# Three layer norms, the row stores and the first weight split put inside the attention pipelines, two steps behind each block, and two shared experts made one

**Trace summary.** How to read it: one execution, slowest core, us unless ns; L and a number is a source line. 1 busy time by engine, 2 the same in 40 slices (tenths; PEclk the granted TensorE clock), 3 DMA queues, 4 the chain that set the end, 5 groups by cost and what they waited for, 6 DMA issues and landing times.

```text
span 1613.3 us, 33599 instructions
## 1 busy us (share of the span) xinstructions
PE 1361.5 (84%) x11888; PEld 1076.4 (67%) x11888; DVE 888.0 (55%) x2095; ACT 585.6 (36%) x1227; POOL 642.9 (40%) x863
## 2 busy tenths in 40 slices
PE   5999839979999999679799999289989998878950
PEld 3666518967777777568799999266656765756840
DVE  3777564337787777755212122577745554684423
ACT  2444355414444444452122221044534443423410
POOL 5334143036665443300133332167842331507526
PEclk9999958979999999689899999599979998697995
DMA  5000000010000000201499896400000000106964
GB/s 195 2 1 0 2 27 26 1 43 14 15 10 2 2 1 1 79 14 40 179 326 334 324 330 223 156 2 1 15 10 12 14 7 11 63 1 206 386 188 143
DMA packets 46708, 137.39 MB, mean 85 GB/s; under 512 B 6445, under 2 KB 29118, under 8 KB 40448
## 3 DMA queue, kind: packets, MB, share of 16 engines
q1 hardware_dynamic: 32288, 110.05, 19.4%
q0 software_dynamic: 7536, 19.67, 3.8%
q10 hardware_dynamic: 6768, 6.16, 1.1%
HBM read 119.21 MB, written 17.56 MB: 85 GB/s over the span
## 4 chain that ended last, share of the span: by engine, by line
PE 61%; DVE 12%; issue 8%; POOL 7%; DMA 6%; ACT 4%; DVEq 1%; SPq 0%; POOLq 0%; ACTq 0%
PE ps L1023 9%; PE ps L1142 9%; PE ps L888 8%; PE ps L841 7%; PE ps L1154 4%; PE ps L936 4%; PE ps L914 4%; PE ps L905 3%; DMA row_in<-rows_of,from_u 3%; PE ps L808 2%; PE ps L832 2%; PE ps L943 2%; PE ps L829 2%; PE ps L867 2%; POOL y_back L652 2%
## 5 line engine op out<-in xcount | busy, mean ns | idle before, releaser
L1560 DVE TENSOR_REDUCE negmax<-ps 128x8 f32<-128x1024 f32 x128 | 156.4, 1222 | 106.9 <-PE ps L841 106.6
L1214 ACT ACTIVATE probsT_all<-ps 128x1024 f32<-128x1024 f32 x128 | 131.1, 1025 | 223.4 <-PE ps L841 223.4
L1142 PE MATMUL ps<-hT,w_tile 128*128 128x128 f32 x1624 | 199.5, 278 | 7.1 <-DMA w_tile<-in_w_f 6.4
L1142 PEld LDWEIGHTS ps<-hT,w_tile 128*128 128x128 f32 x1624 | 191.0, 194 | 9.5 <-DMA w_tile<-in_w_f 7.7
L660 POOL TENSOR_SCALAR eps_sum<-mv 128x1 f32<-128x1 f32 x112 | 24.8, 222 | 325.0 <-DVE mv L1499 303.9
L841 PE MATMUL ps<-qe,kf 32*128 32x256 f32 x1280 | 149.8, 380 | 0.0
L841 PE MATMUL ps<-ke,qf 32*128 32x256 f32 x1024 | 145.7, 403 | 0.0
L606 POOL DMA_INDIRECT row_in<-rows_of,from_u x86 | 82.8, 963 | 140.1 <-DVE to_u L1917 88.0
L1207 ACT ACTIVATE hT<-ps,vecs 128x128 f32<-128x128 f32 x206 | 70.1, 392 | 165.8 <-PE ps L1127 130.3
L936 PE MATMUL ps<-probsT_all,va 128*32 128x128 f32 x2560 | 104.4, 281 | 9.0 <-ACT probsT_all L1214 4.2
L841 PEld LDWEIGHTS ps<-qe,kf 32*128 32x128 f32 x1280 | 108.5, 185 | 4.3 <-issue 2.5
(11 more groups left out here) (262 smaller groups left out, 3207.3 us busy)
## 6 DMA issues: line engine op xcount, KB each, us to landing
w_tile<-in_w_f SPq DMA_DIRECT2D x39, 1536.0 KB, 8.7
w_tile<-in_w_f SPq DMA_DIRECT2D x47, 385.0 KB, 5.8
back_of<-w_odd ACTq DMA_DIRECT2D x47, 128.0 KB, 5.8
ctxT<-in_ctxT SPq DMA_DIRECT2D x32, 128.0 KB, 2.0
rows_of<-row_of SPq DMA_DIRECT2D x8, 512.0 KB, 3.8
y_back<-back_of SPq DMA_DIRECT2D x8, 512.0 KB, 4.9
w_even<-in_w_att SPq DMA_DIRECT2D x3, 1024.0 KB, 7.8
w_raw<-in_w_f SPq DMA_DIRECT2D x2, 1026.0 KB, 5.2
```

The costliest lines, as they stand in the source:

```text
L1142: last = mm(ps[:, 2 * which + at.two, fc * P:(fc + 1) * P], w[:, col:col + P], rowT[:, at.two, c, :], start=c == 0, stop=c == KC - 1)
L1214: nc.scalar.activation(half_of(probsT_all, half), ps[:, 2:4].rearrange("p b n -> p (b n)"), ACT.Exp, scale=HD ** -0.5).then_inc(S["probs"], 1)
L1560: nc.vector.tensor_reduce(m, ps[:, 0:2].rearrange("p b (h k) -> p (b h) k", h=HB), AX.X, ALU.max, negate=True).then_inc(S["s_max"], 1)
```

**Timings so far.**

| | us |
|---|---|
| median of 3 runs | 1620.72 (1620.16 to 1625.3) |
| the profiled execution | 1615.14 |
| its span | 1613.3 |
| PE, busy | 1361.5 (84%) |
| DVE, busy | 888.0 (55%) |
| ACT, busy | 585.6 (36%) |
| POOL, busy | 642.9 (40%) |

**Task.**

```python
x = x + L0_attn(layernorm(x))        # ATT0, then MLP:  r = a + attn(ln(a)); r + gelu(ln(r) @ w1 + b1) @ w2 + b2
x = x + L0_xattn(layernorm(x), ctx, ctx, pad)                 # XATT0
x = x + L0_ffn(layernorm(x))         # ATT1, then MOE0: r = a + attn(rms(a)); h = rms(r); r + shared(h) + experts(h)
x = x + L1_attn(layernorm(x))        # RET (retention)
x = x + L1_xattn(layernorm(x), ctx, ctx)                      # XATT1
x = x + L1_ffn(layernorm(x))         # MOE1: one expert of 2 x 128 hidden columns for all tokens, 16 experts of 128 routed
# routed, MOE0 and MOE1: probs = softmax(h @ router); the two best experts of each token; sum of weight * expert(h)
# shared expert of both: (silu(h @ w_gate + b1) * (h @ w_up + b3)) @ w_down
```

**Modification.**

`norm_stage` is gone. Its parts are now steps of the attention pipelines of ATT0, ATT1 and XATT1, for the tile two steps behind the one being weighed, and the pipelines have one more step at their end. The sum of x and r, the bias and the low part go from VectorE to GpSimd; the copy of ATT1's values goes from VectorE to ScalarE; the logits get a copy for each tile on ScalarE in place of one on VectorE; the normed rows are stored tile by tile from a buffer of two. The first weights are loaded ahead of the block and split in four pieces in steps 11 to 14. `feed_forward` waits for four tiles at a time where it waited for all. The two shared experts of MOE1, 128 hidden columns each, become one with two chunks.

```diff
-F_EXPERTS = {MLP: 2, MOE0: 1, MOE1: 2}
+F_EXPERTS = {MLP: 2, MOE0: 1, MOE1: 1}
 F_CHUNKS = {MLP: 4, MOE0: 4, MOE1: 1}
+D_CHUNKS = {MLP: 4, MOE0: 4, MOE1: 2}
 F_ROUTED = {MLP: 0, MOE0: 8, MOE1: 16}
 F_TILES = {MOE0: (2 * NT * P + 8 * (P - 1)) // P, MOE1: (2 * NT * P + 16 * (P - 1)) // P}
...
+N_PER_TILE = {"lg_out": (0, 1, 1), "lg_sb": (0, 1, 1), "n_base": (2, 1, 1), "n_sq": (0, 1, 0)}
+PIECES = 4
+NEXT = {ATT0: MLP, ATT1: MOE0, XATT1: MOE1}
...
-                    step({d: Tile((s + d) // NT, (s + d) % NT, (s + d) % 2, (s + d) % 4) for d in range(-2, 4) if first <= s + d < end})
+                    step({d: Tile((s + d) // NT, (s + d) % NT, (s + d) % 2, (s + d) % 4) for d in range(-3, 4) if first <= s + d < end})
...
+            written_out(end, end + 2)
...
+        def normed(at, d=-2):
+            tile = at.get(d)
+            return tile if tile is not None and tile.l in NEXT else None
+        def piece_of(at, ahead):
+            tile = at.get(-2)
+            if tile is None or tile.l not in NEXT or not isinstance(tile.t, int):
+                return None
+            k = tile.t - (NT - 2 - PIECES - 1 + ahead)
+            return k if 0 <= k < PIECES else None
+        def piece(f, k):
+            n = d_cols(f)
+            return slice(n * k // PIECES // 2 * 2, n * (k + 1) // PIECES // 2 * 2 if k + 1 < PIECES else n)
...
+            def load_first(f):
+                n, src = d_cols(f), A["w_f%d" % f]
+                if f == MOE1:
+                    sp.dma_start(w_first[:, 0:n].rearrange("p (e n) -> p e n", e=2),
+                                 src[0:2].rearrange("e p n -> p e n")).then_inc(S["w_first_in"], 16)
+                else:
+                    sp.dma_start(w_first[:, 0:n], src[0]).then_inc(S["w_first_in"], 16)
+            load_first(MLP)
+            def load_second():
+                wait(sp, "x_done", tiles_of(ATT0, NT - 1))
+                sp.dma_start(w_raw[:, 0:d_cols(MLP)], A["w_f%d" % MLP][1]).then_inc(S["w_raw_in"], 16)
...
+            def store_row(at):
+                tile = normed(at)
+                if tile is not None and NEXT[tile.l] != MLP:
+                    f = NEXT[tile.l]
+                    sp.wait_ge(S["n_norm"], n_reached("n_norm", f, tile.t))
+                    to = rows_dram[f].rearrange("(t p) d -> t p d", p=P)
+                    to = to[tile.t] if isinstance(tile.t, int) else to[bass.ds(tile.t, 1)].rearrange("a p d -> (a p) d")
+                    sp.dma_start(to, nv[:, tile.p]).then_inc(S["rows_out"], 16)
...
+            def norm_root(tile):
+                if tile is None:
+                    return
+                f, p = NEXT[tile.l], tile.p
+                wait_apart(pool, ("n_var", n_reached("n_var", f, tile.t)))
+                per, eps = (1.0 / D, 1e-6) if f == MOE0 else (1.0, 1e-5)
+                nc.gpsimd.tensor_scalar(eps_sum[:, p], mv[:, p, 1:2], per, eps, ALU.mult, ALU.add).then_inc(S["pool_n"], 1)
+                pool.wait_ge(S["pool_n"], n_reached("pool_n", f, tile.t))
+                nc.gpsimd.tensor_tensor(rstd[:, p, 0:1], eps_sum[:, p], half_neg[:, 0:1], ALU.pow).then_inc(S["n_rstd"], 1)
+            def norm_base(tile):
+                if tile is None:
+                    return
+                f, t = NEXT[tile.l], at_tile(tile.t)
+                x, k = x_all[:, t], 0
+                wait_apart(pool, ("n_norm", n_reached("n_norm", f, tile.t)))
+                if f != MOE1:
+                    k = 1
+                    nc.gpsimd.tensor_tensor(x, x, r_all[:, t], ALU.add).then_inc(S["n_base"], 1)
+                if f != MOE0:
+                    if k:
+                        wait_apart(pool, ("n_base", n_reached("n_base", f, tile.t, k)))
+                    nc.gpsimd.tensor_tensor(x, x, (row("b2") if f == MLP else bs2[:]).unsqueeze(1), ALU.add).then_inc(S["n_base"], 1)
+            def norm_low(tile):
+                if tile is None:
+                    return
+                f, t = NEXT[tile.l], at_tile(tile.t)
+                wait_apart(pool, ("fT_hi_sb", n_reached("fT_hi_sb", f, tile.t)), ("n_base", n_reached("n_base", f, tile.t)))
+                nc.gpsimd.tensor_tensor(fT_lo[:, t], hT_n[:, tile.p:tile.p + 1], fT_hi[:, t].bitcast(f32),
+                                        ALU.subtract).then_inc(S["fT_sb"], 1)
+            def first_low(at):
+                k = piece_of(at, 1)
+                if k is None:
+                    return
+                f = NEXT[at[-2].l]
+                cols = piece(f, k)
+                pool.wait_ge(S["w_hi_sb"], f * PIECES + (0 if f == MLP else 1) + k + 1)
+                if k == PIECES - 1 and f != MOE0:
+                    pool.wait_ge(S["f_bias_sb"], 1 if f == MLP else 1 + F_EXPERTS[MLP])
+                last = nc.gpsimd.tensor_tensor(w_lo[:, cols], w_first[:, cols], w_hi[:, cols].bitcast(f32), ALU.subtract)
+                if k == PIECES - 1:
+                    last.then_inc(S["w_lo_sb"], 1)
             def step(at):
                 if 3 in at:
                     inverse_root(at[3], 0, at[3].p)
+                norm_root(normed(at))
+                if 3 in at:
                     if at[3].l in TWO_NORMS:
                         inverse_root(at[3], 1, at[3].p)
                 if 2 in at:
                     padding(at[2])
...
-            def norm_stage(f):
...
+            def split_second():
+                b, n = buffer(MLP, 1), d_cols(MLP)
+                pool.wait_ge(S["w_hi_sb"], PIECES + 1)
+                nc.gpsimd.tensor_tensor(low(b, 0, n), w_raw[:, 0:n], high(b, 0, n).bitcast(f32), ALU.subtract).then_inc(S["w_lo_sb"], 1)
...
+            def turn_normed(tile, at):
+                if tile is None:
+                    return
+                f, t = NEXT[tile.l], tile.t
+                pe.wait_ge(S["n_norm"], n_reached("n_norm", f, t))
+                if 2 in at:
+                    wait(pe, "qk_sb", at[2])
+                elif not (isinstance(t, int) and t == 0):
+                    pe.wait_ge(S["n_sb"], n_reached("n_sb", f, t - 1))
+                    if f != MLP:
+                        pe.wait_ge(S["lg_sb"], n_reached("lg_sb", f, t - 1))
+                for c in range(KC):
+                    last = tr(ps[:, B_QK, c * P:(c + 1) * P], nv[:, tile.p, c * P:(c + 1) * P], ident)
+                last.then_inc(S["n_out"], 1)
+            def logits(tile):
+                if tile is None or NEXT[tile.l] == MLP:
+                    return
+                f = NEXT[tile.l]
+                w = router[:, :, 0:8] if f == MOE0 else router[:, :, 8:24]
+                pe.wait_ge(S["n_sb"], n_reached("n_sb", f, tile.t))
+                for c in range(KC):
+                    last = mm(ps[:, B_QK, D:D + F_ROUTED[f]], hT_n[:, tile.p, c, :], w[:, c, :], start=(c == 0), stop=(c == KC - 1))
+                last.then_inc(S["lg_out"], 1)
             def step(at):
                 now, out, late = at.get(0), at.get(-1), at.get(-2)
                 done = None if out and out.l == RET else out
                 if late and late.l != RET:
                     late = None
                 if 2 in at:
-                    project(at[2], False)
+                    project(at[2], False, normed(at, -3))
                 if now and now.l != RET:
...
                     weigh_values(now, 0)
+                turn_normed(normed(at), at)
                 scores((by_query(to_max, 1) if to_max else []) + (by_key(now, 1) if now else []))
                 if late:
                     out_project(late, at)
                     out_project(done, at)
                 if 3 in at:
                     turn_in(at[3], at)
+                logits(normed(at))
...
-            def norm_stage(f):
...
-                wait(pe, "x_done", tiles_of(LAST[f], NT - 1))
-                norm_pipeline(pe, step, in_full=f != MLP)
...
                     b = buffer(f, p)
                     if g == 0:
                         pe.wait_ge(S["w_lo_sb"], weights_reached(f, e))
+                    if e == 0:
+                        pe.wait_ge(S["fT_sb"], NT * f + (g + 1) * GT)
...
+                    if e == 0 and g == 0:
+                        pe.wait_ge(S["n_sb"], NT * (f + 1))
+                        if f != MLP:
+                            pe.wait_ge(S["lg_sb"], NT * f)
...
-                pe.wait_ge(S["fT_sb"], NT * (f + 1))
-                if f != MLP:
-                    pe.wait_ge(S["lg_sb"], f)
...
+            def norm_turned(tile):
+                if tile is None:
+                    return
+                f, t, p = NEXT[tile.l], tile.t, tile.p
+                act.wait_ge(S["n_out"], n_reached("n_out", f, t))
+                if not isinstance(t, int) or t >= 1:
+                    act.wait_ge(S["fT_sb"], n_reached("fT_sb", f, t - 1))
+                    if f != MLP:
+                        act.wait_ge(S["lg_out"], n_reached("lg_out", f, t - 1))
+                if f == MOE1:
```

(109 more changed lines are left out.)

231 lines of the change are left out of this document (47 added, 184 removed).

**Estimate beforehand.** TensorE was taken as the limit inside the pipelines (127.6 of 130 us busy in ATT1), not in the stages between. 87 + 9 - 46 - 3 = 47 us gained gave 1574 us; 1573 was expected, from 1550 to 1595.

**After the run.** New time over old: 0.9721, so faster.

| | us |
|---|---|
| before, median of 4 runs | 1622.5 (1620.16 to 1625.3) |
| after, median of 4 runs | 1576.03 (1575.51 to 1577.82) |
| ratio after to before | 0.9721, 95% interval 0.969 to 0.9752 |
| span of the profiled execution, before and after | 1613.3, 1573.7 |

A forecast was written before the change was run, and what follows sets the result against it.

The forecast's parts named there:

- The large term: Between attention and dense work in MLP, MOE0 and MOE1: three stages shrink to one tile's chain, 87 us gained.
- What the closing of the gaps brings, 87 us: Between attention and dense work: 33 us gained for the MLP, 31 for MOE0 and 23 for MOE1.
- What the pipelines take back, 46 + 3 us: In the attention pipelines: moved work costs 0.7 us x 16 in ATT0, 1.1 x 32 in routed ones; weight pieces 3 us.
- TensorE's turns and logits: In the pipelines at full clock: about 0.35 us a tile for turns and 0.45 for logits.
- ScalarE's copies: In the pipelines: extra copies ahead of the copy the next projection needs cost some 0.3 us a step.
- VectorE has room: In the pipelines: VectorE, busy 98.9 of 130 us, can take the moved work.
- 3 us for the four pieces of the first weights: In the pipelines: the weight pieces cost 3 us in all.
- The strongest way to the other side: Norm work ahead of maxima's injection and GpSimd's roots adds 2.2 us in 48 steps, 106 us: 1630 us; slower, chance 0.04.
- The 9 us of an early clock and fewer accumulations: Warm clock where dense work starts and half the accumulations in MOE1's shared expert: some 9 us gained, an estimate.

**Why the prediction was right in sum, and where its steps missed.**

The prediction was 1573 us, from 1550 to 1595; the kernel takes 1576.0. The measured gain is 40 to 50 us (ratio 0.9721, 0.969 to 0.9752), the forecast 47. The large term held. The others missed, and not so that they cancel: in the two profiles the terms give 87.9 us from the gaps and 7.3 elsewhere, less 55.6 in the pipelines, 39.6 us. That the medians lie 46.5 us apart, so close to 47, is in part luck: the profiled execution of before lay 7.4 us below its median, and those 7 us are in no term.

The main cause: three stages in which TensorE had little to do are gone, and the same work costs less inside the pipelines. The gaps between the last residual of a block and its dense matmuls shrank from 101.2 us in sum (36.4, 36.4, 28.4) to 13.3 (3.2, 5.2, 4.9), and the three blocks grew by 55.6 us. With only the place of the work undone, the same functions run tile by tile behind each block, the kernel took 1732.8 us in place of 1576.0; the steady intervals between tiles were 10.99, 8.84 and 10.47 us, those of the kernel before (10.99, 8.85, 10.47), and the gaps 72.5, 73.0 and 66.8 us. So the place of the work makes the growth of the steps, and it closes the gaps. The size of the gain is read from the gaps of the kernels before and after, since those stages, without overlap of tiles, are twice as long as the old ones.

**What the closing of the gaps brings, 87 us: right.** 33, 31 and 23 us were expected and 33.2, 31.2 and 23.5 measured. The chain of one tile at the low clock (moments, root, rows, turn, and logits in the routed layers) was read from the stage of before, and it is the same chain that is left: 234.71 to 237.89 us behind ATT0. Its 3.7 us from residual to turned rows were counted from the start of the residual (659.84 to 663.53 us), the 5.2 with logits from its end.

**What the pipelines take back, 46 + 3 us: 55.6 us measured, near in sum and wrong in its parts.** I took TensorE's turns and logits and ScalarE's copies as the price of a step, 0.7 us in ATT0 and 1.1 in ATT1 and XATT1, so 11 us for ATT0 and 35 for the other two. ATT0 grew by 26.2 us and the other two by 29.4; the steady steps grew by 1.36, 0.69 and 0.58 us. That too low a price for one block and too high a one for the steps of the others add up to nearly the right sum is luck. TensorE's part is real in all three: with each tile turned twice the intervals grew by 0.22, 0.23 and 0.22 us, 8 us in the three blocks. The logits were not tested alone. But ScalarE's copies, for which I had put 0.3 us a step without a row, show no cost: TensorE's idle time ahead of the projection that needs ScalarE's copy went from 0.35 to 0.39 us a step in ATT0, from 0.17 to 0.12 in ATT1 and from 0.00 to 0.01 in XATT1. And in ATT0 "VectorE has room" failed. It was read from a window of ATT1 alone, and busy time of 98.9 in 130 us says nothing of where in a step an engine is waited for. TensorE's idle time grew from 0.45 to 1.16 us a step in ATT0, 0.44 of it for the attended rows of VectorE, and stayed in ATT1 (0.17, 0.19) and XATT1 (0.00, 0.01). A step of ATT0 runs from the residual through VectorE's norms and attended rows, TensorE's scores, and VectorE's maxima to the next residual. One more VectorE operation of 0.43 us a step cost 0.28 us in ATT0, 0.15 in ATT1 and nothing in XATT1, 9 us in the three blocks. GpSimd's low part of the normed tile, 0.72 us, falls on the chain of maxima there, and an operation of 128x16 takes 0.61 us in place of 0.17; with that work held until the residual ATT0's interval fell from 12.35 to 11.77 us, though the kernel as a whole took 1579.8 us, no gain, since ATT1's grew from 9.54 to 9.77 and its last steps by 4 us. So the collision (0.6 us) and TensorE's turns (0.2) are 0.8 of ATT0's 1.36 us; that the rest is the norm's other VectorE work, 1.0 us a step, is an estimate from the 0.28 us that 0.43 us of it cost.

The Trainium skill, page "SBUF — State Buffer", section "Who interferes with whom", says that a VectorE instruction with two SBUF inputs contends with a GpSimd instruction that reads SBUF, that one in a 2-port mode contends with GpSimd too, and that the loser is blocked for the whole of the other's instruction. The trace agrees in the times, though it does not show the mode of the second operation, which has one input: beside two GpSimd operations that ended at 199.18 and 200.41 us, the VectorE operations ended at 199.22 and 200.44 and took 0.67 and 1.19 us in place of 0.17.

**The last steps of a block were missed.** I had 3 us for the four pieces of the first weights. The last four intervals grew by 11.3, 11.2 and 4.2 us, 27 us together. With GpSimd's share of the pieces left out (1.27 us each for 514 columns, 1.99 for 768) the three blocks were 9.7 us shorter and the kernel took 1572.9 us. A part of the rest goes with the clock: TensorE waited 2.7 us for a residual in each of two steps near ATT0's end, and the clock fell behind each. Below are these two waits, then the last steps of ATT0 before and after, those of ATT1 before and after, and the window from 206 us to the dense matmuls (us, busy us and instructions by engine, PEclk, DMA, GB/s):

```profile
201.33 0.30 PE L971 MATMUL ps<-const,nmx 128*128 128x128 f32 x1 [2.68 <-DVE r_all L1766]
214.72 0.30 PE L971 MATMUL ps<-const,nmx 128*128 128x128 f32 x1 [2.68 <-DVE r_all L1766]
...
173.00:208.00 35.00, 28.66 (x275) 17.96 (x275) 15.37 (x40) 11.49 (x22) 2.04 (x2) 0.97 0.00 1
188.00:234.00 46.00, 36.07 (x274) 21.73 (x275) 22.07 (x52) 16.61 (x35) 16.60 (x25) 0.77 0.01 1
631.00:659.00 28.00, 23.81 (x272) 16.09 (x270) 13.13 (x28) 11.02 (x19) 2.04 (x2) 1.00 0.01 1
635.00:674.00 39.00, 31.73 (x294) 22.45 (x294) 18.35 (x36) 18.65 (x39) 18.62 (x23) 0.82 0.05 15
...
206.00:238.00 32.00, 23.16 (x150) 13.31 (x150) 11.98 (x28) 10.49 (x21) 10.06 (x16) 0.66 0.06 17
```

In the last four intervals of the three blocks the clock stood at 0.50 for 2.5, 0 and 0 us before and for 22.1, 14.9 and 4.1 us after. If all of TensorE's work took twice as long at half the clock and all of it were waited for, half of the 38.6 us added would be lost, 19 us: an estimate, and an upper one. How the 27 us divide between clock and longer chains no run here separates; the pieces of the weights act on both.

**The strongest way to the other side did not come about; its mechanism is real in ATT0 and only in part elsewhere.** I named the norm work ahead of the injection of maxima (VectorE makes of the turned maxima what TensorE adds to the next scores) as what could make it slower, at 1630 us, by 2.2 us a step. The steps grew by 1.36 us at most. Putting those moments behind the injection did not help, it made the kernel 37 us slower (1613.2 us). In ATT1 and XATT1 VectorE has to wait for TensorE's turned maxima there, 0.85 us in XATT1, and the moments fill that wait; behind it they delay GpSimd's root, the normed rows and the attended rows, and TensorE waits about 1 us a step for those. The order of the change is the better one of the two, and the busy time of TensorE in XATT1 shows it: 99.87 of 100 us, against 90.69.

**The 9 us of an early clock and fewer accumulations: at most 3.9 shown, and none of it the clock.** No row stood behind this term. The MLP's dense matmuls took 91.9 us before and after: the last tiles' steps and chain leave TensorE at 0.50, and behind the first dense matmul the clock stayed there for 5.4 us, as it had for 5.5 before. MOE1's shared expert, now one, took 46.6 us in place of 51.6 from its first to its last dense matmul, of which 3.9 are left at the end, and 0.6 in the kernel with the stages of their own. MOE0 to RET's first residual is 2.1 us shorter, but kernels with the same code there differed by 10 us in it. Not foreseen was a loss of 3.5 us ahead of XATT0. The next first weights, 1.5 MB, are now loaded on the queue that brings the context tiles, ahead of them, and the first projection of keys waits:

```profile
339.54 2.07 PE L937 MATMUL ps<-ctxT,w_odd 128*128 128x128 f32 x8 [3.13 <-DMA ctxT<-in_ctxT]
```

A gain of 4.5 us in RET, a block that the change does not touch, is a turn of the clock and not a gain of the change: kernels with the same code took 16.6 to 21.0 us for one interval there.

**What to carry to other kernels.**

A stage that runs one short chain per tile leaves the main engine idle and at the low clock (0.61 and 0.50 here); put its work into the pipeline ahead of it, where one tile's chain remains at the end, and pay what the pacing engine's own share costs (here 55.6 us for gaps shortened by 87.9). Price what moves in by the place in the loop of waits, not by an engine's busy share: an operation in a queue ahead of what another engine waits for can cost most of its time (0.28 of 0.43 us in ATT0), and one that fills a wait can cost nothing (XATT1), so that a step "earlier" for one result can make another late. Keep long GpSimd operations away from short VectorE chains on the loop, count the clock of the last steps of a block too, and issue a large prefetch behind the small loads that the next step waits for.

**What the runs showed of the hardware that was not expected.**

The same instructions at the turn from RET to XATT1 took one of three lengths: the interval from RET's thirteenth residual to its fourteenth is 21.0 us in the profiles of the kernel before and of three of the others, 18.0 to 18.2 in three, with the change among them, and 16.6 in one. TensorE waits 2.98 us for nothing that the profile shows, and from about the end of this wait its clock is low for longer or shorter, or not at all. Before, and then after (windows of 5 us, columns as above):

```profile
1175.00:1180.00 5.00, 3.57 (x23) 2.30 (x24) 1.33 (x2) 0.00 (x0) 3.07 (x2) 0.55 0.00 1
1180.00:1185.00 5.00, 4.68 (x29) 1.96 (x27) 1.23 (x1) 0.98 (x2) 0.00 (x0) 0.50 0.00 0
1185.00:1190.00 5.00, 4.84 (x20) 3.49 (x20) 2.39 (x7) 0.00 (x0) 0.00 (x0) 0.50 0.00 0
...
1157.00:1162.00 5.00, 4.48 (x28) 2.46 (x30) 0.42 (x2) 0.38 (x1) 2.24 (x1) 0.66 0.00 0
1162.00:1167.00 5.00, 3.94 (x40) 2.33 (x36) 2.54 (x3) 0.60 (x1) 0.00 (x0) 1.00 0.00 0
```

The clock stayed at 0.50 to 0.55 for the 15 us shown before, and was back at 1.00 within 5 us after. In the profile with 16.6 us, that of the kernel with one more operation of moments, it stayed at 1.00. With the interval that follows it the two shown differ by 4 us, a tenth of the change's gain, in single profiles.
